# A softmax stage with its mask added on VectorE, and a delta stage with a re-slotted solve, split transfers and a four-step loop

## The diff under test

In the softmax stage the two matmuls that wrote the mask into PSUM go. The queries carry a negative scale, and four VectorE passes a pair (tensor_tensor_reduce) add a positive mask to the negated scores, write the sums to SBUF and take the row minima; ScalarE takes the exponentials from SBUF with scale -1. The next scores wait for these passes and no longer for the exponentials. The copy of the turned probabilities is one pair later, at the head of VectorE's turn, and TensorE turns the two halves of a pair in two portions.

In the delta stage the solve starts in slot 6 with a new count of operations for each slot, each slot's first solve operation stands before the wait for the features, the grams go out in three parts, the lanes are fetched by group (the first group before the second is sent), the solved matrices go out and come back by group with a semaphore for each, and all five engines' loops hold four steps.

```diff
     first = lag + 2
     for s in range(first):
         step(s, s % 2, lambda k, s=s: s - k >= 0)
-    turns = (n - ahead - first) // 2
+    turns = (n - ahead - first) // unroll
     with eng.Fori(0, turns) as i:
-        for u in range(2):
-            step(2 * i + (first + u), (first + u) % 2, lambda k: True)
-    for s in range(first + 2 * turns, n + lag):
+        for u in range(unroll):
+            step(unroll * i + (first + u), (first + u) % 2, lambda k: True)
+    for s in range(first + unroll * turns, n + lag):
         step(s, s % 2, lambda k, s=s: s - k < n)
 
...
...
                     normalise(s)
                 for g in range(PAIRS):
                     k = PAIRS * (s - 1) + g
+                    if alive(live, g, 3):
+                        dve.wait_ge(pt_turned, count(k - 3))
+                        if begun(k - 5):
+                            dve.wait_ge(pv_done, count(k - 5))
+                        dve.tensor_copy(probsT[(g - 3) % 2][:, :, :], halves(ps_t)[:, :, 0:SCORES]).then_inc(pt_ready, 1)
                     if alive(live, g, 1):
                         w = (g - 1) % DEPTH
                         dve.wait_ge(exp_ready, count(k - 1))
...
                         w = g % DEPTH
                         dve.wait_ge(s_done, count(k))
                         if begun(k - DEPTH):
-                            dve.wait_ge(exp_ready, count(k - DEPTH))
+                            dve.wait_ge(pt_turned, count(k - DEPTH))
+                        dve.nop(nofuse=True)
                         src = halves(ps_s[g % 2])
-                        dve.tensor_reduce(neg_max[w][:, :, 0], src[:, :, 0:P], AX, ALU.max, negate=True).then_inc(max_ready, 1)
-                        dve.tensor_reduce(neg_max[w][:, :, 1], src[:, :, P:SCORES], AX, ALU.max, negate=True).then_inc(max_ready, 1)
+                        for i in range(2):
+                            for j, cols in ((0, slice(0, P)), (1, slice(P, SCORES))):
+                                dve.tensor_tensor_reduce(probs[w][:, i, cols], src[:, i, cols], const["neg_mask"][:, cols], 1.0, NOTHING, ALU.add, ALU.min,
+                                                         neg_max[w][:, i, j:j + 1]).then_inc(max_ready, 1)
                     if live(0):
                         read_v(s, u, J_USES[2 * g])
-                    if alive(live, g, 2):
-                        dve.wait_ge(pt_turned, count(k - 2))
-                        if begun(k - 4):
-                            dve.wait_ge(pv_done, count(k - 4))
-                        dve.tensor_copy(probsT[g % 2][:, :, :], halves(ps_t)[:, :, 0:SCORES]).then_inc(pt_ready, 1)
...
                         read_j(s, u, J_USES[2 * g])
                     if live(1):
                         w = g % DEPTH
-                        act.wait_ge(max_ready, count(k, 2))
-                        if begun(k - DEPTH):
-                            act.wait_ge(pt_turned, count(k - DEPTH))
+                        act.wait_ge(max_ready, count(k, 4))
+                        act.nop(nofuse=True)
                         for i in range(2):
                             for j, cols in ((0, slice(0, P)), (1, slice(P, SCORES))):
-                                mm = act.activation(probs[w][:, i, cols], halves(ps_s[g % 2])[:, i, cols], ACT.Exp, bias=neg_max[w][:, i, j:j + 1],
+                                mm = act.activation(probs[w][:, i, cols], probs[w][:, i, cols], ACT.Exp, scale=-1.0, bias=neg_max[w][:, i, j:j + 1],
                                                     accum_out=sums[w][:, i, j:j + 1])
                         mm.then_inc(exp_ready, 1)
...
                 if begun(k - 2):
-                    pe.wait_ge(exp_ready, count(k - 2))
+                    pe.wait_ge(max_ready, count(k - 2, 4))
                 dst = halves(ps_s[g % 2])
                 q, key = qT[w], kT[w]
-                for i in range(2):
-                    pe.matmul(dst[:, i, 0:SCORES], const["ident_bf"][:, :], const["neg_mask_bf"][:, :], start=True, stop=False)
                 for tile, cols in ((0, slice(0, P)), (1, slice(P, SCORES))):
                     for i in range(2):
                         rows = slice(E * i, E * (i + 1))
-                        mm = pe.matmul(dst[:, i, cols], q[rows, g, tile * P:(tile + 1) * P], key[rows, g, 0:(tile + 1) * P], start=False, stop=(tile == 1))
+                        mm = pe.matmul(dst[:, i, cols], q[rows, g, tile * P:(tile + 1) * P], key[rows, g, 0:(tile + 1) * P], start=True, stop=True)
                 mm.then_inc(s_done, 1)
 
-            def turn(k, g):
+            def turn(k, g, i):
                 pe.wait_ge(probs_ready, count(k, 4))
-                if begun(k - 1):
+                if i == 0 and begun(k - 1):
                     pe.wait_ge(pt_ready, count(k - 1))
-                for i in range(2):
-                    for c in range(3):
-                        mm = pe.transpose(halves(ps_t)[:, i, c * P:(c + 1) * P], probs[(g - 2) % DEPTH][:, i, c * P:(c + 1) * P], const["ident"][:, :])
-                mm.then_inc(pt_turned, 1)
+                for c in range(3):
+                    mm = pe.transpose(halves(ps_t)[:, i, c * P:(c + 1) * P], probs[(g - 2) % DEPTH][:, i, c * P:(c + 1) * P], const["ident"][:, :])
+                if i == 1:
+                    mm.then_inc(pt_turned, 1)
 
             def values(item, k, at, w):
...
                         scores(s, k, g, 1 - u)
                     use_j(s, u, 2 * g, live)
                     if alive(live, g, 2):
-                        turn(k - 2, g)
+                        turn(k - 2, g, 0)
                     if alive(live, g, 3):
                         item, w = (s - 1, 1 - u) if g >= 3 else (s - 2, u)
                         values(item, k - 3, (g - 3) % PAIRS, w)
                     use_j(s, u, 2 * g + 1, live)
+                    if alive(live, g, 2):
+                        turn(k - 2, g, 1)
             pipelined(pe, B, LAG, step, ahead=1)
 
 
...
     PREPARE = 14
     LANE_OPS = PREPARE + 2 * COLUMNS
 
-    OPS_TO = {5: 5, 6: 10, 7: 14, 8: 20, 9: 26, 10: 31, 11: 36, 12: 41, 13: 46, 14: 51, 15: 56}
-    OPS_NEXT = {0: 61, 1: 66, 2: 71, 3: 76}
+    OPS_TO = {6: 2, 7: 4, 8: 13, 9: 18, 10: 26, 11: 31, 12: 36, 13: 41, 14: 46, 15: 51}
+    OPS_NEXT = {0: 56, 1: 62, 2: 68, 3: 76}
     DEN_SLOT, O_SLOT, STATS_SLOT, APPLY_SLOT, AGAIN_SLOT = {13: 0, 2: 1}, {4: 0, 7: 1}, 2, 11, 14
...
                     src = scratch["before"].rearrange("s (g q) d -> q s g d", q=Q4)[q, :, half * n:(half + 1) * n, :]
                     sp.dma_start(residual[L * q:L * (q + 1), half * n:(half + 1) * n, :], src).then_inc(loaded, 16)
 
-            def send_gram(item, g2, w):
-
-                sp.wait_ge(gram_ready, count(item, QUADS, QUADS // 2 * (g2 + 1)))
+            def send_gram(item, part, w):
+
+                g2, heads = (0, slice(0, H)) if part == 0 else (1, slice(HS * (part - 1), HS * part))
+                sp.wait_ge(gram_ready, count(item, QUADS, QUADS // 2 * g2 + (QUADS // 2 if part == 0 else QUADS // 4 * part)))
                 for q in range(Q4):
-                    dst = scratch["gram"][w].rearrange("(g q h) (s c) -> g q s h c", g=GROUPS, q=Q4, c=L + 2)[g2, q]
-                    sp.dma_start(dst, gram[L * q:L * (q + 1), g2, :, :]).then_inc(gram_sent[g2], 16)
-
-            def step(s, u, live):
-                if live(1):
-                    send_gram(s - 1, 1, 1 - u)
+                    dst = scratch["gram"][w].rearrange("(g q h) (s c) -> g q s h c", g=GROUPS, q=Q4, c=L + 2)[g2, q][:, heads, :]
+                    sp.dma_start(dst, gram[L * q:L * (q + 1), g2, heads, :]).then_inc(gram_sent[g2], 16)
+
+            def fetch_lanes(item, g2, w):
+
+                half = slice(H * Q4 * g2, H * Q4 * (g2 + 1))
+                sp.wait_ge(gram_sent[g2], count(item, 16 * Q4 * (1 + g2)))
+                sp.nop(nofuse=True)
+                if begun(item - 1):
+                    sp.wait_ge(lane_done, count(item - 1, LANE_OPS, PREPARE))
+                sp.dma_start(lanes[half, :, :].rearrange("p s c -> p (s c)"), scratch["gram"][w][half, :]).then_inc(lanes_in, 16)
+
+            def step(s, u, live):
+                if live(1):
+                    send_gram(s - 1, 2, 1 - u)
+                if live(2):
+                    sp.wait_ge(lane_done, count(s - 2, LANE_OPS))
                     for g2 in range(GROUPS):
-                        sp.wait_ge(gram_sent[g2], count(s - 1, 16 * Q4))
-                    sp.nop(nofuse=True)
-                    if begun(s - 2):
-                        sp.wait_ge(lane_done, count(s - 2, LANE_OPS, PREPARE))
-                    sp.dma_start(lanes[:, :, :].rearrange("p s c -> p (s c)"), scratch["gram"][1 - u]).then_inc(lanes_in, 16)
-                if live(2):
-                    sp.wait_ge(lane_done, count(s - 2, LANE_OPS))
-                    sp.dma_start(scratch["solved"][u], solved[u][:, :, :].rearrange("p r s -> p (r s)")).then_inc(solved_sent, 16)
```

(76 more changed lines are left out.)

## The computation

```python
def _L0_attn_b_ref(x, ...):                # 16 heads of 64
    ...
    scores = jnp.einsum('bqhe,bkhe->bhqk', q, k) * scale
    scores = jnp.where(causal, scores, -jnp.inf)
    pattern = jax.nn.softmax(scores, axis=-1)
    z = jnp.einsum('bhqk,bkhe->bqhe', pattern, v)
    return jnp.einsum('bqhe,hed->bqd', z, W_o) + b_o

def _L1_attn_a_ref(h, ...):                # 256 batches, a recurrence over 32 positions, 16 heads
    ...                                    # hq, hk: relu features of q and k, normalised to sum 1
    key_denom = ...                        # einsum of the running sum of hk with hk
    hb = hb * key_denom
    hk = hk / (key_denom + EPS)
    denominator = jnp.einsum('bhsd,bhsd->bhs', denom_acc, hq)[..., None]
    def step(W, inp):
        q_t, k_t, v_t, b_t = inp
        v_old = jnp.einsum('bhd,bhdv->bhv', k_t, W)
        new_v = b_t * (v_t - v_old)
        W = W + jnp.einsum('bhd,bhv->bhdv', k_t, new_v)
        return (W, jnp.einsum('bhd,bhdv->bhv', q_t, W))
    _, outs = lax.scan(step, W0, (qs, ks, vs, bs))
    ...
```

## Where the time went without the edit

| what | value |
|---|---|
| median of 3 runs | 4521.35 us (4517.3 to 4523.68) |
| the profiled execution's own time | 4526.19 us |
| its span | 4524.4 us |
| TensorE busy | 3785.9 us (84%) |
| VectorE busy | 3153.9 us (70%) |
| ScalarE busy | 2281.5 us (50%) |
| GpSimd busy | 1642.5 us (36%) |
| mean granted clock of TensorE | 0.911 |
| packets of gram, lanes, solved and inverse transfers' queue | 336160, 97.34 MB |

### One profiled run, no edit

How to read it: one execution, slowest core, us unless ns; L and a number is a source line. 1 busy time by engine, 2 the same in 40 slices (tenths; PEclk the granted TensorE clock), 3 DMA queues, 4 the chain that set the end, 5 groups by cost and what they waited for, 6 DMA issues and landing times. The chain is left out here.

```text
span 4524.4 us, 156185 instructions
## 1 busy us (share of the span) xinstructions
PE 3785.9 (84%) x55663; PEld 2730.2 (60%) x55663; DVE 3153.9 (70%) x10297; ACT 2281.5 (50%) x6822; POOL 1642.5 (36%) x2412
## 2 busy tenths in 40 slices
PE   5669999999999848988888888888888885677776
PEld 4646666666666535666666666666666664454454
DVE  5845555555555657998888888888888885555556
ACT  1336555555555435665565656555656551233331
POOL 1326666666666520222222222222222223333333
PEclk9979999999999989998898989899999996789896
DMA  4000000000000031122111211121122121000001
GB/s 97 0 0 1 1 0 0 0 0 0 0 0 1 9 66 28 32 41 44 41 37 35 44 41 39 32 44 41 30 42 44 41 44 51 2 0 0 0 0 38
DMA packets 344750, 109.36 MB, mean 24 GB/s; under 512 B 288184, under 2 KB 332752, under 8 KB 344144
## 3 DMA queue, kind: packets, MB, share of 16 engines
q1 hardware_dynamic: 336160, 97.34, 10.2%
q10 hardware_dynamic: 7984, 3.87, 0.4%
HBM read 53.96 MB, written 47.19 MB: 22 GB/s over the span
## 5 line engine op out<-in xcount | busy, mean ns | idle before, releaser
L632 POOL TENSOR_SCALAR soft_probs<-soft_probs,soft_inv 128x128 f32<-128x128 f32 (+1 forms) x1024 | 763.1, 763 | 416.6 <-DVE soft_inv L669 416.6
L1275 ACT COPY delta_featT<-delta_ps_f 128x512 f32<-128x512 f32 x1024 | 575.1, 616 | 577.2 <-PE delta_ps_f L1390 575.0
L1390 PE MATMUL delta_ps_f<-const_ident,delta_feat_k 128*128 128x128 f32 x2048 | 440.1, 298 | 241.7 <-issue 204.0
L728 ACT ACTIVATE soft_probs<-soft_ps_s,soft_neg_max 128x128 f32<-128x128 f32 (+1 forms) x1024 | 416.3, 421 | 304.8 <-DVE soft_neg_max L683 304.3
L1114 DVE SCALAR_TENSOR_TENSOR delta_feat_q<-delta_y_q 128x256 f32<-128x256 f32 x1024 | 472.9, 462 | 22.9 <-ACT delta_y_k L1301 22.8
L1121 DVE TENSOR_TENSOR delta_feat_k<-delta_y_k 128x256 f32<-128x256 f32 x1024 | 439.5, 429 | 0.0
L1213 DVE TENSOR_TENSOR delta_products<-delta_solved,delta_coeff 128x31 f32<-128x31 f32 (+15 forms) x992 | 355.8, 359 | 108.7 <-ACT delta_y_k L1301 55.4
L1390 PE MATMUL delta_ps_f<-const_ident,delta_feat_q 128*128 128x128 f32 x2048 | 411.8, 285 | 17.2 <-issue 17.2
L1390 PEld LDWEIGHTS delta_ps_f<-const_ident,delta_feat_k 128*128 128x128 f32 x2048 | 233.7, 145 | 315.1 <-issue 247.2
L1375 PE MATMUL delta_ps_j<-w_delta_qkvb,delta_hT 128*128 128x512 f32 x768 | 399.3, 630 | 0.5 <-ACT delta_hT L1292 0.5
L1211 DVE TENSOR_TENSOR delta_solved<-delta_solved,delta_products 128x31 f32<-128x31 f32 (+15 forms) x992 | 393.6, 397 | 3.5 <-PE delta_ps_f L1390 0.2
(11 more groups left out here) (266 smaller groups left out, 8529.7 us busy)
## 6 DMA issues: line engine op xcount, KB each, us to landing
scratch_gram<-delta_gram SPq DMA_DIRECT2D x256, 68.0 KB, 4.3
delta_lanes<-scratch_gram SPq DMA_DIRECT2D x32, 544.0 KB, 4.3
scratch_solved<-delta_solved SPq DMA_DIRECT2D x32, 512.0 KB, 5.1
delta_inverse<-scratch_solved SPq DMA_DIRECT2D x256, 64.0 KB, 2.2
scratch_before<-residual SPq DMA_DIRECT2D x32, 128.0 KB, 1.8
residual<-scratch_before SPq DMA_DIRECT2D x8, 512.0 KB, 10.5
scratch_after<-residual SPq DMA_DIRECT2D x256, 16.0 KB, 1.4
residual<-scratch_after SPq DMA_DIRECT2D x32, 128.0 KB, 2.1
```

What stands on the lines that cost most here:

```text
L632: pool.tensor_scalar(probs[w][:, i, cols], probs[w][:, i, cols], inv[w][:, i, j:j + 1], None, ALU.mult).then_inc(probs_ready, 1)
L728: mm = act.activation(probs[w][:, i, cols], halves(ps_s[g % 2])[:, i, cols], ACT.Exp, bias=neg_max[w][:, i, j:j + 1], accum_out=sums[w][:, ...
L1275: act.copy(featT[i][:, :, :].rearrange("p n (c s) -> p c n s", c=2)[:, :, :, 0:L], ps_f[i][:, :].rearrange("p (c n s) -> p c n s", c=2, s= ...
L1390: mm = pe.transpose(ps_f[i][:, at:at + P], feat[n][:, unit % RING, half, :], const["ident"][:, :])
```

## On the chip

Change in run time: -3.7%.

| what | before | after |
|---|---|---|
| median | 4522.52 us (4517.3 to 4523.75) | 4351.69 us (4349.02 to 4354.6) |
| ratio, 95% interval | | 0.9625, 0.9608 to 0.9641 |
| span of the profiled execution | 4524.4 us | 4352.8 us |
| first to last weight load of the softmax stage's scores | 1211.0 us | 1202.7 us |
| first to last start of a solve in the delta stage (31 items, an item being one step of eight batches) | 1973.7 us | 1812.5 us |

Of the 171.6 us of span, 161.2 came from the delta stage and 8.3 from the softmax stage. The forecast had 180 and 85.

A forecast was written before the change was run, and what follows sets the result against it. The prediction took TensorE to bound the softmax stage, and TensorE and VectorE stalling together to bound the delta stage. Its terms summed as 4521 - 85 (softmax) - 180 (delta) = 4256 us, range 4160 to 4390.

The forecast's parts named there:

- softmax term: Softmax stage: taking the mask matmuls away was to give 0.33 us a pair over 256 pairs, -85 us.
- TensorE and VectorE stall together in the delta stage: Delta stage: both engines busy about 513 of 600 us; VectorE's waits summed to 5.8 us over 31 items, -180 us.
- the cut from 6.2 to 5.8: Delta stage: 6.2 us an item was lowered to 5.8 because TensorE may hold part of VectorE back.
- The solve a slot later and the smaller second lanes transfer: Delta stage: would remove most of VectorE's lanes wait of 5.06 us an item, 4.5 us.
- its way to a slower kernel: Softmax ring adding 0.25 us for 256 pairs, delta stage's stalls merely moved: 4585 us; chance of slower 0.04.
- The four-step loop halves the stall at the loop's end: Delta stage: saves 1.0 us an item at the loop's end and 0.7 of the wait for the keys.
- The larger loop body costs nothing: Delta stage: the longer four-step loop body was given no cost in the sum.
- Taking the masks away frees 0.33 us a pair: Softmax stage: TensorE, busy 300.00 us of a stretch, sets the pace; about half the masks' time counted, -85 us.
- The ring of reductions, exponentials and reciprocal: Softmax stage: passes of 0.68 us and exponentials of 0.475 make 4.62 us plus about 0.4, +0.25 us for 256 pairs.

## Looking back

### Why the sum came near and the softmax term missed

The main cause of the gain is the delta stage, where the longer loop, the transfers by group and the later solve took stalls away: its items (one step of eight batches each, 31 from the first solve to the last) went from 63.67 to 58.47 us, 161 of the 171.6 us of span. Its parts work together. The four-step loop alone brought 67 us, 2.2 us an item. The solve's new slots alone brought 8 us, 0.3 us an item. With transfers and loop changed but the solve's counts for the slots as before an item takes 59.36 us, so the slots bring 0.89 us on top of the rest. What is left of the 5.20 us, about 2.1, goes to the transfers by group together with the solve operation that was moved ahead of the wait for the features; these two were not run apart, nor the transfers alone. The new route of the solved matrices has no share in it: with them sent whole, after the lanes' second fetch, the time was the same (ratio 0.9618 against 0.9625), so the grams and lanes by group are what is left of the transfers.

**TensorE and VectorE stall together in the delta stage, and the gain is summed from VectorE's waits.** Right. VectorE's busy share went from 86% to 94%, and TensorE's granted clock, between the levels of 1.2 and 2.4 GHz, rose on average from 0.91 to 0.97 as its pauses shrank; what the clock alone gave was not run apart. The item gave 5.20 us where 5.8 was forecast: 161 us instead of 180. That this came so near is partly luck, since the terms below were off in both directions: the loop was put at 1.7 us an item and brought 2.2, the later slots and smaller transfers were put at 4.5 and brought about 3.0, and the cut from 6.2 to 5.8 came from no row.

**The solve a slot later and the smaller second lanes transfer take away 4.5 us of VectorE's wait for the lanes (the gram matrices as fetched for the solve).** Too large. The wait fell from 5.06 to 1.5 us. The later slots alone brought only 8 us, though: the lanes' wait fell to 2.1 us, but TensorE then waited 5.3 us an item for the inverse matrices, which come at the other end of the same chain of transfers and solve. So the wait was moved, which the prediction had only as its way to a slower kernel. Moving one part of the chain from grams over lanes and solve to inverse did not shorten it; with the transfers by group besides, the inverse was waited for 6.1 us in 1600.

**The four-step loop halves the stall at the loop's end, 1.0 us an item, and takes 0.7 of VectorE's wait for the keys that ScalarE activates.** Too small for the kernel before, where the loop alone was worth 2.2 us an item. The stalls named issue, 1.93 us an item, and a third of the wait for the keys were counted, and nothing of the lanes' wait; by the starts of successive solves an item with a loop's end took about 69.5 us and one without 60.3. So an end cost 9.2 us; in one such item it was 3.1 us of stall on VectorE, then 3.7 us for the keys, then 2.6 us more for the lanes. The changed kernel has more slack, and there an end costs 3.4 to 4 us; setting only its loops back to two steps cost 16 us, about 0.5 us an item. The Trainium skill, "Runtime: NRT & Kernel Launch", section "Instruction fetch mechanics", says that a taken branch whose target lies outside the current window of prefetched pages makes the engine fetch it anew before it goes on. By that rule each end stalls, however long a body that exceeds the window is, which agrees with the stalls on VectorE: 2.6 to 4.3 us in the delta stage's loops of two steps and 2.4 to 3.7 us in those of four, over all runs. No run here shows the fetch itself.

**The larger loop body costs nothing.** Right as far as the runs show: the loop alone gave 67 us for about seven ends fewer, 9.6 us each.

**Taking the masks away frees 0.33 us a pair, 85 us, for TensorE alone sets the softmax stage's pace.** This is the step that failed. The stage gave 8 us. The masks' time on TensorE was even underrated, 0.42 us a pair by the starts of the blocks. But the stage stood right above a second limit: ScalarE reads a projection, takes the exponentials, copies and reads the next projection, and the single PSUM bank of the projections is then written anew. With nothing but the masks left out that ring took 4.67 us against the 4.75 that TensorE had taken, and the kernel was 41 us faster, not the 107 that 256 pairs of 0.42 us would give. The change then made the ring longer, 4.80 us: the four exponentials of a pair, which read SBUF instead of PSUM, took 1.76 us where they had taken 1.58. With one copy of 0.35 us taken off ScalarE such pairs went from 4.80 to 4.52 us, though the kernel as a whole was 24 us slower, since VectorE, which took the copy, then stalled at each end of that stage's loop.

The rest of the loss is the change's own too. The stage gave 46 us with the masks alone left out and 8 us with the whole change. Read gap by gap (a gap is the time from one pair's scores to the next pair's, eight to a batch, 32 batches), of these 38 us some 23 lie in the one gap behind the output projection, 4.43 against 5.15 us: there TensorE waits 0.7 us a batch for VectorE's addition to the residual, which stands behind the moved copy, which in turn waits for the second portion of the turned probabilities. Some 8 us are the longer ring, in two gaps of 0.13 us a batch, and some 13 the first two gaps, of which that with the batch's first two whole projections went from 4.80 to 5.01 us; two other gaps give about 9 us back. With one more VectorE pass of 0.42 us that gap took 5.29 or 5.87 us and the kernel 54 us more, so there VectorE's passes stand in the chain, while nothing changed in the gaps limited by ScalarE. Turning in two portions costs 0.84 us of TensorE where one took 0.75. The copy's place, the portions and the passes were not run apart.

**The ring of reductions, exponentials and reciprocal could make it slower.** It did not. Its new passes take 0.29 and 0.42 us each, not the 0.68 assumed, and in the gaps that ScalarE limits one more pass changed nothing.

The total, 4352 us, lay inside the range of 4160 to 4390 and 96 us above the forecast of 4256, of which 77 us are the softmax term and 19 the delta stage's.

### What to carry to other kernels

An engine that is busy all the time is the limit only by the distance to the next ring; before a cut on it is priced, add up the ring through the scarcest buffer (here ScalarE's four jobs and the one bank, 4.67 us beside 4.75), and ask whether the change makes that ring itself longer (4.80). Price a loop's end by the period of items with one and without one, not by the stall in the list of waits, since the lateness travels along the chain. Before one link of a chain is moved in time, look at who waits at its other end.

### What the runs showed of the hardware

- A loop's end stalled VectorE 2.4 to 4.3 us in the delta stage, and it shows in the time by how little slack the engine has. The softmax loop of the changed kernel pays 0.2 us a turn for it (38.1 against 37.9 us a batch), with one copy more on VectorE 3.8 us (41.1 against 37.3), with one pass more about 1 us (40.1 against 39.1).
- Six transposes of 128x128 in a burst occupy TensorE for 0.75 us, two bursts of three 0.84 us.
- VectorE's fused add-and-minimum from PSUM with an output to SBUF took 0.288 us for 128 and 0.420 us for 256 elements, 1.03 ns an element over a fixed 0.16 us, and reading the result out (0.083 us) overlapped the next pass.
- The same exponential on ScalarE over 128x256 took 475 ns from PSUM and 494 ns from SBUF; four of a pair with their read-outs took 1.58 and 1.76 us.
